# Layer 0's softmax in a two-layer gated cross-attention and expert kernel: the exponential reads the scores in PSUM head by head, with the row's extreme as its bias

### What is the reference?

```python
# x: (32, 128, 128), ctx_1024: (32, 77, 128), float32
x = x + tanh(g_xattn[0]) * _L0_xattn_ref(_layernorm(x), ctx_1024, ...)   # 8 heads of 64
x = x + tanh(g_ffn[0])   * _L0_ffn_ref(_layernorm(x), ...)               # top 2 of 8 experts
x = x + tanh(g_xattn[1]) * _L1_xattn_ref(_layernorm(x), ctx_1024, ...)   # 16 heads of 8
x = x + tanh(g_ffn[1])   * _L1_ffn_ref(_layernorm(x), ...)               # top 2 of 8 experts

# _L0_xattn_ref
q = (x @ Wq).reshape(B, N, 8, 64).transpose(0, 2, 1, 3)
k = (context @ Wk).reshape(B, M, 8, 64).transpose(0, 2, 1, 3)
v = (context @ Wv).reshape(B, M, 8, 64).transpose(0, 2, 1, 3)
attn = softmax(einsum('bhnd,bhmd->bhnm', q, k) * 64 ** -0.5)
out = einsum('bhnm,bhmd->bhnd', attn, v).transpose(0, 2, 1, 3).reshape(B, N, 512) @ Wo + bo
```

### What was edited?

In layer 0 alone, VectorE no longer subtracts. It takes the minimum of scores that are made negative by the factor -1/8 in the copy of the turned weight, and ScalarE's exponential becomes eight instructions of 128x77 that read PSUM with scale -1 and that minimum as bias. `exp` counts two a step, one for each bank, and the score matmuls wait for each bank by itself and go bank by bank, three and three. Layer 1 keeps its way, with counts adapted (left out below).

```diff
             def score0(b):
-                w.wait_ge("shifted", b)
                 if b == 0:
                     w.wait_ge("weight_turned_dve", 2)
-                for i, (q, part, k) in enumerate([(xt_h, 0, 0), (xt_h, 0, 1), (xt_h, 1, 0), (xt_h, 1, 1), (xt_l, 0, 0), (xt_l, 0, 1)]):
-                    done = pe.matmul(banks[:, S_BANK[k], 0:4 * NKEY], q[:, g % 2, tok],
-                                     k0_t[:, g % 2, part, j, 4 * k:4 * k + 4, :].rearrange("p h n -> p (h n)"),
-                                     start=i < 2, stop=i >= 4)
+                for k, read in ((0, ("exp", 2 * b - 1)), (1, ("exp", 2 * b))):
+                    w.wait_ge(*read)
+                    for i, (q, part) in enumerate([(xt_h, 0), (xt_h, 1), (xt_l, 0)]):
+                        done = pe.matmul(banks[:, S_BANK[k], 0:4 * NKEY], q[:, g % 2, tok],
+                                         k0_t[:, g % 2, part, j, 4 * k:4 * k + 4, :].rearrange("p h n -> p (h n)"),
+                                         start=i == 0, stop=i == 2)
                 done.then_inc(sem("scores"))
...
-                    act.activation(turned_w[0], banks[:, weight_bank[0], :], ACT.Copy).then_inc(sem("weight_turned_act"))
+                    act.activation(turned_w[0], banks[:, weight_bank[0], :], ACT.Copy, scale=-(DK0 ** -0.5)).then_inc(sem("weight_turned_act"))
...
                 elif kind == "exp0":
                     b = t[1]
-                    w.wait_ge("shifted", b + 1)
-                    act.activation(prob[:, b % 2, :, :], prob[:, b % 2, :, :], ACT.Exp, scale=DK0 ** -0.5).then_inc(sem("exp"))
+                    w.wait_ge("row_max", b + 1)
+                    w.wait_ge("prob_turned", 2 * (b - 1))
+                    for k in (0, 1):
+                        for h in range(4 * k, 4 * k + 4):
+                            done = act.activation(prob[:, b % 2, h, :], banks[:, S_BANK[k], h % 4 * NKEY:(h % 4 + 1) * NKEY], ACT.Exp,
+                                                  bias=row_min[:, b % 2, h:h + 1], scale=-1.0)
+                        done.then_inc(sem("exp"))
...
                 elif kind == "score0":
                     b = t[1]
-                    soften(b, b, prob[:, b % 2, :, :], 2 * (b - 1))
+                    s_view = banks[:, S_BANK[0]:S_BANK[1] + 1, 0:4 * NKEY].rearrange("p k (s n) -> p k s n", n=NKEY)
+                    w.wait_ge("scores", b + 1)
+                    dve.tensor_reduce(row_min[:, b % 2, :].rearrange("p (k s) -> p k s", k=2), s_view, AX.X, ALU.min).then_inc(sem("row_max"))
...
                 elif kind == "divide0":
                     b = t[1]
-                    w.wait_ge("exp", b + 1)
+                    w.wait_ge("exp", 2 * b + 2)
```

More of the change, by code:

```diff
@@ L535, in flamingo_two_layers @@
         row_max = sbuf("row_max", [P, 2, UH])
+        row_min = row_max
         inv_sum = sbuf("inv_sum", [P, 2, NH1])
@@ L976, in score1 @@
                 w.wait_ge(f"k_stack{g % 2}", 16 * 3 * HEAD_SETS * (g // 2 + 1))
-                w.wait_ge("shifted", NSEQ + u)
+                w.wait_ge("exp", 2 * NSEQ)
+                w.wait_ge("shifted", u)
                 w.wait_ge("hidden", hiddens(BLOCKS[0]))
@@ L997, in turn1 @@
             def turn1(u):
-                w.wait_ge("exp", NSEQ + u + 1)
+                w.wait_ge("exp", 2 * NSEQ + u + 1)
                 w.wait_ge("xb", BLOCKS[0])
@@ L1153, in _ @@
                     w.wait_ge("block_w_dve", i + 1)
-                    w.wait_ge("shifted", NSEQ + layer * U1)
+                    w.wait_ge("exp", 2 * NSEQ)
+                    w.wait_ge("shifted", layer * U1)
                     w.wait_ge("hidden", hiddens(i - 1))
@@ L1297, in _ @@
                     u = t[1]
-                    w.wait_ge("shifted", NSEQ + u + 1)
+                    w.wait_ge("shifted", u + 1)
                     act.activation(prob1_of(u), prob1_of(u), ACT.Exp, scale=DK1 ** -0.5).then_inc(sem("exp"))
```

### What did one profiled run look like?

The page is one execution under the profiler, slowest core; times in us unless marked ns, Lnnn a source line. Parts: engine busy times, 40 slices in busy tenths (PEclk is TensorE's granted clock), DMA queues, the critical chain, the costliest instruction groups (busy, mean ns, idle before and its releaser), DMA issues.

```text
span 756.0 us, 16395 instructions
## 1 busy us (share of the span) xinstructions
PE 641.4 (85%) x4501; PEld 583.9 (77%) x4501; DVE 566.5 (75%) x1971; ACT 425.1 (56%) x1147; POOL 447.4 (59%) x665
## 2 busy tenths in 40 slices
PE   6889798988967879998779898899889986699997
PEld 5678687877857879898668787888778875689885
DVE  3369698887876797997886888988878776355784
ACT  2466465755543555665656776777755752344462
POOL 4034347677656877886563344767755774766661
PEclk9999999998986899999988999999989995799999
DMA  9445667444432334435443435534514002333555
GB/s 257 132 114 139 186 171 209 122 122 134 130 92 84 94 99 141 115 104 153 133 123 88 117 85 97 128 83 104 117 36 120 26 24 79 108 93 102 139 174 160
DMA packets 127382, 89.47 MB, mean 118 GB/s; under 512 B 30996, under 2 KB 116276, under 8 KB 127260
## 3 DMA queue, kind: packets, MB, share of 16 engines
q1 hardware_dynamic: 110844, 64.93, 33.9%
q0 software_dynamic: 8128, 17.65, 7.1%
q10 hardware_dynamic: 8320, 5.85, 2.9%
HBM read 50.73 MB, written 39.85 MB: 120 GB/s over the span
## 4 chain that ended last, share of the span: by engine, by line
PE 36%; DVE 30%; ACT 10%; issue 10%; POOL 6%; SPq 3%; DMA 3%; DVEq 1%; ACTq 0%; POOLq 0%
PE banks L1158 9%; PE banks L1177 5%; DVE row_max L1408 5%; PE banks L1022 4%; DVE prob L1411 4%; POOL x_rows L1889 3%; DVE row_sum L1462 2%; PE banks L904 2%; ACT prob L1288 2%; SPq L814 2%; DVE x_res L1738 2%; PE banks L1007 2%; POOL y_rows L1896 1%; PE banks L989 1%; PE banks L1081 1%
## 5 line engine op out<-in xcount | busy, mean ns | idle before, releaser
L1896 POOL DMA_INDIRECT y_rows<-y_sb,result_at x134 | 130.8, 976 | 61.7 <-issue 24.0
L1158 PE MATMUL banks<-xb,up 128*128 128x128 f32 x820 | 123.4, 290 | 20.9 <-DVE hidden L1714 10.6
L1889 POOL DMA_INDIRECT x_rows<-xm,row x120 | 120.1, 1001 | 32.9 <-issue 28.4
L1158 PEld LDWEIGHTS banks<-xb,up 128*128 128x128 f32 x820 | 110.6, 203 | 30.8 <-issue 14.0
L1851 POOL TENSOR_TENSOR v_flat<-v_raw,row_head 104x64 f32<-104x64 f32 (+1 forms) x128 | 55.9, 464 | 76.2 <-ACT v_raw L1325 75.7
L1022 PE MATMUL banks<-v_flat,prob_t 128*128 128x108 f32 (+2 forms) x640 | 88.6, 288 | 2.9 <-ACT prob_t L1309 1.2
L1022 PEld LDWEIGHTS banks<-v_flat,prob_t 128*128 128x128 f32 (+1 forms) x640 | 81.4, 201 | 10.5 <-ACT prob_t L1309 6.8
L1309 ACT ACTIVATE prob_t<-banks 128x512 f32<-128x512 f32 x192 | 72.9, 434 | 29.3 <-PE banks L989 29.3
L1408 DVE TENSOR_REDUCE row_max<-banks 128x8 f32<-128x616 f32 x96 | 75.5, 786 | 16.4 <-PE banks L981 9.3
L1177 PE MATMUL banks<-down,hidden 128*128 x536 | 84.4, 282 | 0.1
L1817 POOL TENSOR_TENSOR prob<-prob,inv_sum 128x616 f32<-128x616 f32 x32 | 39.0, 1219 | 61.4 <-DVE inv_sum L1465 61.3
(11 more groups left out here) (235 smaller groups left out, 1565.0 us busy)
## 6 DMA issues: line engine op xcount, KB each, us to landing
vo_flat<-v_rows SPq DMA_DIRECT2D x32, 256.0 KB
x_norm<-x_rows SPq DMA_DIRECT2D x74, 72.0 KB
v_rows<-vo SPq DMA_DIRECT2D x38, 128.0 KB
x_far<-x_rows SPq DMA_DIRECT2D x60, 72.0 KB
gathered<-y_rows ACTq DMA_DIRECT2D x32, 128.0 KB
q_rows<-up_raw SPq DMA_DIRECT2D x8, 512.0 KB, 2.8
q_even<-q_rows SPq DMA_DIRECT2D x12, 256.0 KB
q_odd<-q_rows SPq DMA_DIRECT2D x12, 256.0 KB
```

The costliest lines, as they stand in the source:

```text
L1158: done = pe.matmul(banks[:, UP_BANK[i % 2], part * P:(part + 1) * P], block_w[:, i % WR, part // 2, part % 2 * P:(part % 2 + 1) * P], xb[: ...
L1889: pool.indirect_dma_start(out=x_rows[layer][:, :], out_offset=bass.IndirectOffsetOnAxis(ap=row[:, n, c:c + 1], axis=0), in_=xm[:, i % 2, j ...
L1896: pool.indirect_dma_start(out=y_rows[layer][:, :], out_offset=bass.IndirectOffsetOnAxis(ap=result_at[:, i % (2 * YR):i % (2 * YR) + 1], ax ...
```

### How long did it take before?

| | before |
|---|---|
| median of the runs | 754.29 us |
| the profiled execution's own time, its span | 757.75 us, 756.0 us |
| busy in the span: TensorE, VectorE, ScalarE, GpSimd | 641.4, 566.5, 425.1, 447.4 us |
| layer 0's attention, 34 to 236 us of the span: TensorE, VectorE, ScalarE, GpSimd | 169.99, 162.06, 111.86, 116.42 us of 202.00 |
| granted TensorE clock in that stretch | 0.92 |
| share of the whole chain of waits: ScalarE prob L1288 | 1.7% |

### Faster or slower?

Run time went up by 1.2%.

The changed kernel took 763.6 us (761.1 to 767.83 in 10 runs) against 754.57 us (752.92 to 756.78 in 10 runs) for the kernel before, a ratio of 1.0119 with a 95% interval of 1.0097 to 1.0141: 9.0 us slower. The profiled execution has a span of 763.1 us where before had 756.0.

A forecast was written before the change was run, and what follows sets the result against it. The prediction took layer 0's softmax chain, the sum waiting for the exponential, as what often holds a step. About 18 steps growing 2 to 7 us together, plus about 1 us for later copies, gave 758.5 us, range 750 to 767.

The forecast's parts named there:

- VectorE, with the subtraction gone, idles until the exponentials are done: Layer 0's attention: the sum still waits for ScalarE's exponential, so VectorE idles despite losing 0.81 us a step, 26 us of work.
- The chain from the maximum's start to the sum's: Layer 0's softmax: maximum, subtraction, exponential and sum follow without a gap, 2.30 us from the maximum's start to the sum's.
- VectorE's two other instructions: One key subtraction and one residual update, 0.465 + 0.342 = 0.81 us, said to fill the old exponential's time on VectorE.
- Eight exponentials of 1.6 to 1.9 us: ScalarE, each step: 0.19 to 0.23 us per 77-column exponential, eight with a 0.1 us tail taking 1.6 to 1.9 us.
- A step on the chain 0.1 to 0.4 us longer: Eight exponentials replace subtraction plus old exponential, 1.53 us; each step on the chain grows 0.1 to 0.4 us.
- Eighteen of 32 steps pay: Line 1288 has 12.9 us of the chain, so some 18 of 32 steps run through it; 2 to 7 us over them.
- One us for ScalarE's later copies: ScalarE gets about 32 us more work, so copies that TensorE's next products wait for come later; about 1 us added.
- Nothing from the earlier wait for the first bank of scores: Waiting for bank 0 alone gives nothing back: the next score products come a step later, when both banks are read.
- The strongest way to the other side: Exponentials 0.15 us apart shorten the step's chain by 0.2 us and VectorE catches up in routing steps: about 748 us; faster's chance 0.28.

### Why was the prediction wrong?

The prediction was 758.5 us, 4.2 us slower; it became 9.0 us slower. That the kernel gets slower because the sum waits for longer exponentials was right. The term that was mis-sized is the number of steps that pay, 18 of 32, together with what a step pays: the steps in which ScalarE is still busy when the scores' minimum is done pay up to 1.1 us, and the prediction had no price for them.

The main cause of the slowdown is the cut of the exponential into eight instructions. With two in place of eight, and the rest of the change as it is, the kernel took 745.79 us, 1.2% faster than before (ratio 0.9878, interval 0.9831 to 0.9925). So the cut costs about 18 us against two instructions (763.6 less 745.79), and the rest of the change, with two exponentials, gains 8.4 (754.21 less 745.79).

What the runs gave, in order of the time from the extreme's start (the extreme is the maximum, or the minimum of negative scores in its place) to the sum's start in a typical step (median over the steps of layer 0, read from the timelines of both engines):

| kernel | exponentials of a step | extreme's start to sum's start | median time |
|---|---|---|---|
| subtraction removed, two exponentials | 0.92 us | 1.81 us | 745.79 us |
| subtraction removed, four | 1.23 us | 2.09 us | 750.98 us |
| before: subtraction and one | 0.72 us | 2.41 us | 754.57 us |
| the change: subtraction removed, eight | 1.84 us | 2.70 us | 763.6 us |
| subtraction kept, eight | 2.11 us | 3.80 us | 793.09 us |

The kernels' times follow that column in order, but not in proportion: with 0.60 us less than before the kernel is 8.4 us faster, with 0.29 us more it is 9.0 us slower.

Point by point:

- That VectorE, with the subtraction gone, idles until the exponentials are done: right. In the changed kernel its sum waits 33.4 us in all for them, against 2.9 before. VectorE lost 23.7 us of work, and the sum came earlier after the extreme in one step alone, the 8th.
- The chain from the maximum's start to the sum's, read as 2.30 us: it is 2.38 by the timeline in that step and 2.41 in the typical one, since the chain's first piece starts inside the maximum. That VectorE's two other instructions filled the time of the old exponential was nearly right: 0.14 us of idle time was left in the typical step.
- Eight exponentials of 1.6 to 1.9 us: right, 1.84, near the upper end. The Trainium skill's page "ScalarE: Activation LUTs", section "Rules for kernel authors", budgets about 0.3 us for an activation with a bias pointer and 0.83 ns an element. As an estimate from that page one of 77 columns takes 0.36 us, close to the 0.34 us that the trace has for a single one. In a row they overlap: eight took 1.84 us in the trace, and not eight times 0.34.
- A step on the chain 0.1 to 0.4 us longer: right for 18 ordinary steps, 0.27 to 0.31 us each, but the forecast of 4.2 us leaves only 0.18 a step (4.2 less 1, over 18). Wrong for 13 further steps in which ScalarE is still at work when the minimum is done, 0.36 to 1.10 us each. The clearest are the 7th, 9th, 13th and 21st, where the exponential starts 1.2 us after the extreme's end in both kernels: the subtraction had been hidden there, and the sum starts 3.83 us after the extreme's start in place of 2.76 (the 13th).
- Eighteen of 32 steps pay: this was the error. The number came from the share that the exponential has in the chain of waits (12.9 us at 0.72 each), and the chain counts only the steps that it passes through. In the kernel before, the sum started within 0.04 us of the exponential's end in 25 of the 32 steps. In the changed kernel the sum came later after the extreme in 31 of the 32, by 0.27 us or more each.
- What became of that: the first seven steps grew by 2.8 us together, and all of it went into a shorter wait for a transfer, `v_rows`, in the 8th; the 9th extreme comes 50.3 us after the first in both kernels. The 23 intervals from there to the last extreme grew by 9.6 us: 6.5 in the 11 whose step finds ScalarE busy, 3.1 in the other 12. The two profiled executions differ by 7.1 us in span (756.0 and 763.1), so some 2 us of the 9.6 were made good in later stages of this pair. The prediction's own sum, with the measured 0.29 us for 18 steps and 1 us for the copies, gives 6.2 us of the 9.0; what it leaves out are the steps with a busy ScalarE.
- One us for ScalarE's later copies: probably too low, but not measured by itself. With the four copies for the routing moved behind the exponentials the sum of the 13th step started 2.70 us after the minimum's start in place of 3.83, yet the kernel took 764.44 us (ratio to before 1.0111, interval 1.0051 to 1.0172), and the other copies then came later. That suggests that the length of ScalarE's work sets those steps; one other order of it was tried.
- Nothing from the earlier wait for the first bank of scores: not tested by itself. The score products bank by bank, without that wait, took 754.4 against 754.21 us.
- The strongest way to the other side, 748 us with exponentials 0.15 us apart: they are 0.21 us apart, (1.84 - 0.34) / 7. The way itself exists, with fewer and longer instructions.

What stays open is how the 9 us divide between the ordinary steps and those in which ScalarE is late. The shares above are read from one execution of each kernel, a delay in one step moves work in its neighbours, and the one run that took the wait away put another in its place.

### What carries over to other kernels?

Before work is moved from an engine to another, lay out both engines' work between the two points at which they meet: here VectorE gave up 0.8 us, but the exponentials that its sum waits for grew by 1.1 us (0.72 to 1.84). Cutting one instruction into n costs about n - 1 times its fixed part on the path, here 7 times 0.15 us; a row's shift need not be that of each head, so one minimum for several heads buys long instructions, as far as the range of the scores allows it. And a share of the chain of waits counts only the steps that the chain passes through: look in the timeline how many others wait for the same instruction (25 here, against 18 by the chain), and in which steps the engine that gets the work is late already.

### What did the hardware show that was not expected?

- Exponentials in a row from PSUM with a bias start 0.21 us apart at 77 columns, 0.28 at 154 ((1.23 - 0.39) / 3) and 0.41 at 308 (0.92 - 0.51). That is 0.15 us and 0.85 ns a column ((0.41 - 0.214) / 231), so with 77 columns 70% of the time is the fixed part.
- The same from SBUF with 77 columns start 0.25 us apart, (2.11 - 0.35) / 7, 0.04 more. The Trainium skill's page "Perfetto Trace Analysis", section "Optimizing Scalar/DVE Operations", gives ScalarE an access overhead of about 93 ns from SBUF and 51 ns from PSUM an instruction; the difference of 42 ns agrees with the trace.
